# Start-up of a two-layer attention kernel: weight loads issued by ScalarE, two load semaphores, k remainder on VectorE

## The chip, the cores and the metric

One Trainium2 chip. The same program runs on all 8 cores, each on 2 of the 16 sequences, with no traffic between cores. The metric is the device time in microseconds (us) of the slowest core.

## The reference, cut to what matters

```python
# x: (16, 512, 128); ffn = two layers of the block below
x = x + 0.5 * ffn(layernorm(x))
x = x + gated_linear_recurrence(layernorm(x))
x = x + 0.5 * ffn(layernorm(x))

def layer(x, wqkv, qs, ks, wo, lg, lb, w1, b1, w2, b2):
    h = shift_token(x)                       # second half of the channels moved on by a token
    q, k, v = split(h @ wqkv)                # 128 -> 3 * 512, 8 heads of 64
    q, k = l2norm(q) * qs, l2norm(k) * ks
    q, k = rotary_xpos(q, k)
    x = x + local_attention(q, k, v) @ wo    # windows of 64, own and previous
    h = layernorm(shift_token(x)) * lg + lb
    a, g = split(h @ w1 + b1)
    return x + (a * gelu(g)) @ w2 + b2
```

The recurrence needs softplus of a parameter vector `a_param`, once for the whole kernel.

## The kernel before, in words

Work is cut into units (one sequence, one tile of 128 tokens) and pairs (the same tile of both sequences of the core): 2 calls of the feed-forward stack, 2 layers, 4 tiles, 2 sequences, so 32 units and 16 pairs. Every engine has an order written out by hand: the tables `PE_AT`, `ACT_AT`, `POOL_AT`, `DVE_AT` and `SP_AT` (lines 35 to 168) give each stage the places that its instances take in that engine's stream. An engine works through its stream in order, and each stage starts with waits on semaphores, so an instruction that waits holds up all that stands behind it on its engine. `Once` (line 280) drops a wait that the engine has already passed.

The product with `wqkv` is made in three single-precision passes that use a rounded part and a remainder: hi times hi, lo times hi, hi times lo (`times_wqkv`, lines 503 to 508). ScalarE rounds each of the three parts of the weight (q, k, v; `round_part`, line 824, recorded as line 689), and the remainder is a subtraction: for q and k on GpSimd (`rest_part`, line 951), for v on VectorE (`rest_wv`, line 1078). For the second layer ScalarE rounds all three parts in one instruction (`round_next`, line 829) and VectorE subtracts in one instruction of 128x1536 (`rest_next`, line 1090).

The start of the streams, in their order:

- SyncE issues every load: x of tile 0, the identity, weight part q, the small parameters, the rotary table of tile 0, weight parts k and v, x of tile 1, the mask, the rest of the rotary table, x of tiles 2 and 3, then `wo`, `w1`, `w2`, the second layer's rotary table and the gate weights (lines 451 to 468). After the remainders it loads the second layer's `wqkv` into the same buffer (line 471).
- ScalarE: waits for GpSimd's memsets (`set_p`), loads its table, then `round_wq`, `exp_of_a` (for softplus; it waits for VectorE's `least_a`), `copy_y0` of tile 0 (reads the transposed, normalised x out of PSUM), `round_wk`, `hi` of pair 0, `squares` of unit 0, `round_wv`, `norms` of unit 0.
- VectorE: statistics and normalisation of tile 0 (`y_stats`, `y_aggr`, `y_norm`), `least_a` (two instructions on `a_param`, lines 1105 and 1106), `softplus` (one long chain of operations on 128x1, each waiting for the one before, lines 1112 to 1123), `y_stats` of tile 1, `rope_0` (scales the rotary table of tile 0), `y_aggr` of tile 1, `rope_q` of unit 0 (line 984, two instructions), `y_stats` of tile 2, `square_sums` of unit 0, `rope_k` of unit 0, `rest_wv`, `y_norm` of tile 1, `rope_q` of unit 1 and so on. `rest_next` stands between `rope_k` of unit 2 and `rope_q` of unit 3.
- GpSimd: `y_std` of tile 0, `rest_wq`, `lo` of pair 0 (the remainder of the activations), `rest_wk`, `y_std` of tile 1, `rotate_q` of unit 0.
- TensorE: `y0_T` of tile 0 (transposes), `qk` of units 0 and 1, `turn_q` of unit 0, `values` of unit 0, `y0_T` of tile 1.

One semaphore, `load_c`, counts the identity and the small parameters together. `y0_T`, `least_a`, `rope_0`, `rope_1`, `rope_rest`, `half_bias` and `bias_of_w1` all wait for both of them. `bias_of_w1` and `out_proj` both wait on `load_2`, which also counts the gate weights.

Of the kernel before, what the change touches and what calls it, by code (L numbers as in the profile page):

```python
# [9 lines left out]
ALU = mybir.AluOpType  # L10
# [9 lines left out]
INNER = HEADS * DH  # L20
# [81 lines left out]
    UNIT: dict(rotate_q="5 12 22 26 37 44 49 55 68 75 84 92 101 108 116 127 143 151 156 168 177 186 190 199 208 218 224 "  # L102
                  "234 237 244 251 259",
         rotate_k="8 15 24 31 38 46 50 59 69 79 87 97 103 111 118 128 146 154 161 171 179 188 196 203 210 221 225 "
                  "235 242 247 256 262",
         clamp="6 13 23 29 39 45 47 57 71 74 86 93 100 113 119 130 144 150 159 170 182 187 191 198 205 219 227 236 "
               "240 250 257 265",
         refine="9 16 25 32 40 48 54 67 72 78 88 95 102 115 120 131 147 153 166 174 184 189 195 202 213 220 231 238 "
                "241 252 260 266",
         norm_k="10 19 27 34 43 53 56 70 73 80 90 98 104 117 121 132 148 157 167 176 185 192 201 204 216 222 233 "  # L110
                "239 248 253 261 268",
         less_0="18 28 35 41 52 61 64 81 83 89 99 106 112 122 126 136 158 163 172 181 193 206 209 212 223 229 243 "
                "249 258 264 269 272",
         less_1="20 30 36 42 58 62 66 82 85 91 105 107 114 123 129 137 160 164 175 183 194 207 211 214 228 232 246 "
                "254 263 267 271 273"),
    PAIR: dict(lo="2 11 21 33 63 76 94 110 141 149 169 178 197 215 230 245",
         inverse_std="51 60 77 96 109 124 133 142 180 200 217 226 255 270 274 275"),
    BETWEEN: dict(x_std="125 134 139 152",
         weigh="135 140 155 165"),
    NORMS: dict(y_std="0 4 7 17 138 145 162 173"),  # L120
    ONCE: dict(rest_wq="1",
         rest_wk="3",
         rope_rest="14",
         rope_1="65")}
DVE_AT = {
    UNIT: dict(rope_q="8 15 23 28 36 41 48 60 76 80 92 102 115 117 131 143 198 211 218 238 251 258 267 275 280 302 305 "
                "317 321 327 336 346",
         rope_k="12 18 26 35 38 43 53 62 78 83 96 104 116 122 134 147 199 215 226 243 253 264 268 277 286 304 306 "
                "318 322 329 343 347",
         square_sums="10 17 24 32 37 42 51 61 77 82 95 105 114 126 137 156 202 210 219 239 255 263 269 276 284 303 "  # L130
                     "313 319 324 333 337 351",
         row_least_0="21 30 39 46 58 67 70 87 89 100 112 119 129 140 151 170 222 231 248 259 271 283 288 291 308 "
                     "315 325 334 344 348 354 362",
         row_least_1="22 31 40 47 59 68 71 88 93 101 113 120 130 141 152 171 224 232 250 260 272 285 289 294 309 "
                     "316 326 335 345 349 355 363",
         invert="33 44 49 54 72 74 90 98 108 109 127 132 148 153 166 184 235 244 261 265 281 292 296 298 328 330 "
                "339 352 360 364 366 368",
         spread="34 45 50 55 73 75 91 99 110 111 128 133 149 154 172 185 237 246 262 266 282 293 297 301 331 332 "
                "340 353 361 365 367 369"),
    PAIR: dict(residual="52 63 84 103 118 139 160 192 254 274 295 307 338 356 370 374",  # L140
         mid_stats="56 65 85 106 123 142 161 193 256 278 299 311 341 358 371 375",
# [1130 lines left out]
```

## Time and profile before

| | us |
|---|---|
| median of 3 runs | 369.09 |
| lowest, highest | 369.02, 370.9 |
| the profiled execution, its own time | 371.31 |
| its span (core 6, the slowest) | 369.5 |
| spans of the 8 cores | 366.1 to 369.5 |

Busy share of the span on core 6: TensorE matmuls 92%, VectorE 85%, ScalarE 73%, GpSimd 71%. The profiled execution took 1.8 us more than its span, which is what lies around the span. A line number is that of the kernel above; where a helper issues the instruction, all its users carry the helper's line (line 689 is every ScalarE copy, line 530 every transpose), so they are told apart by the names of the tiles.

### The profile page before, as it was taken

The page shows a single profiled execution, that of the slowest core. Times are in us where ns is not written, and L with a number is a line of the kernel's source. Part 1 is how long each engine was busy: PE and PEld are TensorE (multiplying, and loading weights), DVE is VectorE, ACT ScalarE, POOL GpSimd, SP SyncE. Part 2 cuts the span into 40 slices and gives each one's busy share as a digit, 9 for nine tenths or more (in the row PEclk, how much of TensorE's full clock was granted, in tenths as well). Part 3 has the DMA queues.
Part 4 walks back from the last instruction along what each step waited for, and adds up shares of the span by engine and source line. Part 5 has one row for each costly group of instructions (what it writes and reads, how often), then busy time and mean ns, then how long its engine had stood idle before and what let it go on. Part 6 is the DMA issues. An engine that isn't in the chain of part 4 may idle for free.

```text
span 369.5 us, 9923 instructions; the slowest of 8 cores (366.1 to 369.5 us)
## 1 busy us (share of the span) xinstructions
PE 341.4 (92%) x3544; PEld 279.5 (76%) x3544; DVE 315.0 (85%) x1059; ACT 267.9 (73%) x552; POOL 264.1 (71%) x414
## 2 busy tenths in 40 slices
PE   0689999999999999998878699999999999999995
PEld 0458788888888888886655477788888888888873
DVE  2989898889788897888899999999959999887554
ACT  2465785878785878788879778798848896685551
POOL 4699789987877886657258776988965988976220
PEclk9956999999999999999999979999999999999999
DMA  6942130000210101100000211201011013000001
GB/s 151 296 158 50 32 74 14 3 4 8 53 31 20 40 3 31 25 9 1 2 0 0 61 31 29 60 3 31 3 31 31 0 31 90 16 16 4 2 0 57
DMA packets 8865, 13.84 MB, mean 37 GB/s; under 512 B 1264, under 2 KB 3952, under 8 KB 8816
## 3 DMA queue, kind: packets, MB, share of 16 engines
q1 hardware_dynamic: 8816, 13.21, 14.1%
q8 instruction: 28, 0.46, 0.6%
q14 instruction: 21, 0.17, 0.1%
HBM read 5.23 MB, written 0.52 MB: 16 GB/s over the span
## 4 chain that ended last, share of the span: by engine, by line
PE 78%; DVE 15%; issue 2%; DMA 1%; POOL 1%; ACT 1%; SPq 0%; DVEq 0%
PE banks L530 22%; PE banks L615 10%; PE banks L579 8%; PE banks L556 8%; PE banks L595 8%; PE banks L506 6%; PE banks L508 5%; PE banks L507 5%; PE banks L631 5%; DMA small<-in_small 1%; DVE S L1002 1%; DVE rot L984 1%; DVE rsin L984 1%; DVE ss L991 1%; DVE yn L1151 1%
## 5 line engine op out<-in xcount | busy, mean ns | idle before, releaser
L884 POOL TENSOR_TENSOR rot<-rot,rsin 128x512 f32<-128x512 f32 x64 | 82.2, 1287 | 6.1 <-DVE rsin L984 6.0
L1002 DVE CUSTOM_DVE_ANT_0 S<-banks,cst,rn 128x128 f32<-128x128 f32 x256 | 72.2, 346 | 6.2 <-PE banks L557 4.7
L910 POOL TENSOR_TENSOR S<-S,mn 128x512 f32<-128x512 f32 x64 | 66.3, 1042 | 8.1 <-DVE mn L1002 7.5
L506 PE MATMUL banks<-wqkv_hi,hT 128*128 128x512 f32 x96 | 46.0, 479 | 5.8 <-POOL hT_lo L877 3.8
L710 ACT ACTIVATE sq<-banks 128x512 f32<-128x512 f32 x64 | 36.7, 600 | 18.0 <-PE banks L508 16.5
L746 ACT ACTIVATE PT<-banks 128x512 f32<-128x512 f32 x64 | 37.3, 601 | 14.2 <-PE banks L530 14.1
L695 ACT ACT_TABLE_LOAD x35 | 44.9, 1283 | 3.5 <-POOL Va L872 2.9
L984 DVE TENSOR_TENSOR rot<-banks,rope 128x512 f32<-128x512 f32 x64 | 43.6, 681 | 4.0 <-ACT sq L710 1.7
L615 PE MATMUL banks<-mT,w 128*128 128x256 f32 (+1 forms) x192 | 44.9, 384 | 0.9 <-ACT mT L689 0.9
L984 DVE TENSOR_TENSOR rsin<-banks,rope 128x512 f32<-128x512 f32 x64 | 43.5, 679 | 0.0
L530 PE MATMUL banks<-cst,rot 128*128 128x128 f32 x256 | 40.0, 282 | 1.0 <-POOL rot L903 0.8
L530 PE MATMUL banks<-cst,S 128*128 128x128 f32 x256 | 39.4, 283 | 0.9 <-DVE mn L1002 0.7
L508 PE MATMUL banks<-wqkv_lo,hT 128*128 128x512 f32 x96 | 39.8, 415 | 0.0
L991 DVE TENSOR_REDUCE ss<-sq 128x16 f32<-128x1024 f32 x32 | 38.7, 1210 | 1.2 <-ACT sq L710 1.0
L507 PE MATMUL banks<-wqkv_hi,hT_lo 128*128 128x512 f32 x96 | 39.7, 414 | 0.0
L615 PEld LDWEIGHTS banks<-mT,w 128*128 128x128 f32 (+1 forms) x192 | 33.0, 178 | 8.1 <-ACT mT L689 1.4
L556 PE MATMUL banks<-KT,QT 64*64 64x128 f32 x512 | 36.6, 284 | 1.9 <-ACT KT L689 0.9
L530 PEld LDWEIGHTS banks<-cst,rot 128*128 128x128 f32 x256 | 30.9, 145 | 8.3 <-POOL rot L903 3.2
L579 PEld LDWEIGHTS banks<-Va,PT 128*64 128x64 f32 x512 | 32.8, 140 | 5.3 <-issue 4.7
L579 PE MATMUL banks<-Va,PT 128*64 128x65 f32 x512 | 36.7, 227 | 0.0
L579 PE MATMUL banks<-Vb,PT 128*64 128x65 f32 x512 | 36.7, 227 | 0.0
L557 PE MATMUL banks<-KT,QT 64*64 64x128 f32 x512 | 36.7, 285 | 0.0
(127 smaller groups left out, 809.6 us busy)
## 6 DMA issues: line engine op xcount, KB each, us to landing
Va<-Vb SPq DMA_DIRECT2D x56, 130.0 KB, 2.3
w_in<-in_wqkv SPq DMA_DIRECT2D x3, 256.0 KB, 5.8
w_in<-in_wqkv SPq DMA_DIRECT2D x1, 768.0 KB, 7.1
w<-in_w SPq DMA_DIRECT2D x2, 341.0 KB, 8.0
xs<-in_x SPq DMA_DIRECT2D x4, 128.0 KB, 7.6
wo<-in_wo SPq DMA_DIRECT2D x1, 512.0 KB, 6.6
rope<-in_consts SPq DMA_DIRECT2D x1, 512.0 KB, 11.7
out<-xs SPq DMA_DIRECT2D x4, 128.0 KB, 1.8
```

The source lines that it names most:

```text
L506: pe.matmul(o, hi, wqkv_hi[:, u.layer, cols], start=True, stop=False)
L507: pe.matmul(o, lo, wqkv_hi[:, u.layer, cols], start=False, stop=False)
L508: return pe.matmul(o, hi, wqkv_lo[:, u.layer, cols], start=False, stop=True)
L530: m = pe.transpose(banks[bank][:, P * c:P * (c + 1)], chunk, ident)
L556: pe.matmul(o[0:64], q[:, 0:64], ka, start=True, stop=True)
L579: m = pe.matmul(banks[bank][keys, (DH + 1) * h:(DH + 1) * (h + 1)], PT[:, u.par, half, h, keys], v[:, u.seq, u.tile, 4 * half + h, :], sta ...
L615: m = pe.matmul(banks[bank][0:rows, WIDE * n:WIDE * (n + 1)], w1[:, p.layer, HID * n + first:HID * n + first + rows], mT[:, p.par, :], sta ...
L695: act.preload_act_table_set(name)
L884: pool.tensor_tensor(c4[:, heads], c4[:, heads], s4[:, heads, 1::-1, :], ALU.add).then_inc(po_add, 1)
L910: pool.tensor_tensor(s4, s4, least, ALU.subtract).then_inc(po_S, 1)
L984: m = dve.tensor_tensor(buf[:, u.par, 512 * n:512 * (n + 1)].rearrange("p (h d) -> p h d", d=DH), q3, table, ALU.mult)
L1002: m = dve.tensor_tensor_reduce(S[:, u.par, half, h % 4, :], banks[bank_of("scores", u.n, e)][:, P * j:P * (j + 1)], mask, rn[:, u.n % 4, h ...
```

## The change

ScalarE issues the three transfers of the first layer's `wqkv` at the head of its stream, and loads its first table before it waits for `set_p`. SyncE no longer issues them; its order becomes x of tile 0, identity, rotary table of tile 0, small parameters, x of tile 1, and so on, and `w1` is issued ahead of `wo`. The identity gets a semaphore of its own (`load_i`), the small parameters another (`load_s`), and `w1` a third (`load_up`). The k part's remainder moves from GpSimd to VectorE, behind `least_a` and ahead of `softplus`. The second layer's remainder is made by three instructions of 128x512 in the place of one of 128x1536. The order of all other stages on every engine stays as it was: the numbers in the tables of GpSimd and VectorE only move up or down for the stages added and removed, so of those tables the diff below keeps the entries that matter.

```diff
@@ POOL_AT @@
     ONCE: dict(rest_wq="1",
-         rest_wk="3",
-         rope_rest="14",
-         rope_1="65")}
+         rope_rest="13",
+         rope_1="64")}
@@ DVE_AT @@
     ONCE: dict(least_a="3",
-         rest_wv="13",
-         rope_0="6",
-         norm_of_w1="29",
-         softplus="4",
-         rest_next="27"),
+         rest_wv="14",
+         rope_0="7",
+         norm_of_w1="32",
+         softplus="5",
+         rest_wk="4",
+         rest_nq="28",
+         rest_nk="29",
+         rest_nv="30"),
@@ sync @@
-            def load_part(n):
-                cols = slice(INNER * n, INNER * (n + 1))
-                sp.dma_start(w_in[:, cols], wqkv_in[0, :, cols]).then_inc(load_w[n], 16)
...
             load_tile(0)
-            sp.dma_start(cst[:, C_IDENT:C_MASK], consts[:, C_IDENT:C_MASK]).then_inc(load_c, 16)
-            load_part(0)
-            sp.dma_start(small[:], small_in).then_inc(load_c, 16)
+            sp.dma_start(cst[:, C_IDENT:C_MASK], consts[:, C_IDENT:C_MASK]).then_inc(load_i, 16)
             load_rope(0, 0, 1, load_r0)
-            load_part(1)
-            load_part(2)
+            sp.dma_start(small[:], small_in).then_inc(load_s, 16)
             load_tile(1)
...
             load_tile(3)
+            for l in range(LAYERS):
+                sp.dma_start(w1[:, l], w1_in[l]).then_inc(load_up, 16)
             sp.dma_start(wo[:].rearrange("p l c d -> p (l c d)"), wo_in).then_inc(load_2, 16)
-            for l in range(LAYERS):
-                sp.dma_start(w1[:, l], w1_in[l]).then_inc(load_2, 16)
...
-            sp.wait_ge(set_lo, 2)
-            sp.wait_ge(set_lo_v, 1)
+            for n in range(3):
+                sp.wait_ge(set_lo[n], 1)
             sp.dma_start(w_in[:], wqkv_in[1]).then_inc(load_wn, 16)
@@ tensor: qk, values, bias_of_w1, y0_T @@
-                    pe_once.wait_ge(set_lo_next if u.layer else set_lo, 1 if u.layer else n + 1)
+                    pe_once.wait_ge(set_lo_next if u.layer else set_lo[n], n + 1 if u.layer else 1)
-                pe_once.wait_ge(set_lo_next if u.layer else set_lo_v, 1)
+                pe_once.wait_ge(set_lo_next if u.layer else set_lo[2], 3 if u.layer else 1)
-                pe_once.wait_ge(load_2, LOADS_2)
-                pe_once.wait_ge(load_c, LOADS_C)
+                pe_once.wait_ge(load_up, 16 * LAYERS)
+                pe_once.wait_ge(load_s, 16)
             def y0_T(p):
-                pe_once.wait_ge(load_c, LOADS_C)
                 pe_once.wait_ge(dv_yn, p.begun + 1)
+                pe_once.wait_ge(load_i, 16)
@@ scalar @@
+            for n in range(3):
+                cols = slice(INNER * n, INNER * (n + 1))
+                act.dma_start(w_in[:, cols], wqkv_in[0, :, cols]).then_inc(load_w[n], 16)
+            tables(LOG_EXP)
             act_once.wait_ge(set_p, 1)
-            tables(LOG_EXP)
             act.activation(primed[:], zero_col[:], ACT.Exp)
@@ gpsimd @@
-            def rest_part(n):
-                cols = slice(INNER * n, INNER * (n + 1))
-                pool_once.wait_ge(set_hi, n + 1)
-                pool.tensor_tensor(wqkv_lo[:, 0, cols], w_in[:, cols], wqkv_hi[:, 0, cols], ALU.subtract)\
-                    .then_inc(set_lo, 1)
+            def rest_wq(p):
+                pool_once.wait_ge(set_hi, 1)
+                pool.tensor_tensor(wqkv_lo[:, 0, 0:INNER], w_in[:, 0:INNER], wqkv_hi[:, 0, 0:INNER], ALU.subtract)\
+                    .then_inc(set_lo[0], 1)
@@ vector @@
-            def rest_wv(p):
-                cols = slice(2 * INNER, 3 * INNER)
-                dve_once.wait_ge(set_hi, 3)
+            def rest_part(n):
+                cols = slice(INNER * n, INNER * (n + 1))
+                dve_once.wait_ge(set_hi, n + 1)
                 dve.tensor_tensor(wqkv_lo[:, 0, cols], w_in[:, cols], wqkv_hi[:, 0, cols], ALU.subtract)\
-                    .then_inc(set_lo_v, 1)
+                    .then_inc(set_lo[n], 1)
...
-            def rest_next(p):
+            def rest_next(n):
+                cols = slice(INNER * n, INNER * (n + 1))
                 dve_once.wait_ge(set_hi, 4)
-                dve.tensor_tensor(wqkv_lo[:, 1], w_in[:], wqkv_hi[:, 1], ALU.subtract).then_inc(set_lo_next, 1)
+                dve.tensor_tensor(wqkv_lo[:, 1, cols], w_in[:, cols], wqkv_hi[:, 1, cols], ALU.subtract)\
+                    .then_inc(set_lo_next, 1)
```

In `least_a`, `rope_0`, `rope_1`, `rope_rest` and `half_bias` the wait for `load_c` becomes one for `load_s`. In `DVE_AT`, `rest_wk` calls `rest_part(1)` and `rest_wv` calls `rest_part(2)`; `rest_nq`, `rest_nk` and `rest_nv` call `rest_next` with 0, 1 and 2.

## Rows read from the trace of the kernel before

**Rows 1.** Spans of the cores and their mean granted TensorE clock.

```profile
core 0: 366.1 us, clock 0.995
core 1: 368.9 us, clock 0.970
...
core 6: 369.5 us, clock 0.970
```

**Rows 2.** Stretches of core 6: length, PE, PEld, DVE, ACT, POOL busy, PEclk, DMA, GB/s.

```profile
0.00:5.00 5.00, 0.00 (x0) 0.00 (x0) 0.80 (x5) 1.49 (x2) 2.92 (x16) 1.00 0.41 66
5.00:10.00 5.00, 0.69 (x2) 0.29 (x2) 2.51 (x11) 2.02 (x6) 1.65 (x2) 1.00 0.91 255
...
20.00:60.00 40.00, 38.77 (x384) 32.04 (x385) 36.96 (x112) 26.98 (x58) 34.59 (x48) 0.83 0.26 68
```

**Rows 3.** The chain that ended last, core 6: start, us, what.

```profile
2.19 5.34 DMA small<-in_small
...
14.03 0.69 DVE rot L984
```

**Rows 4.** Timeline of core 6, VectorE: start us, us, instruction [idle before <-releaser].

```profile
5.43 0.60 DVE L1151 TENSOR_SCALAR yn<-xs,ymv,yrs 128x128 f32<-128x128 f32 x2 [1.23 <-POOL yrs L925]
7.55 0.15 DVE L1105 TENSOR_SCALAR decay<-small 128x1 f32<-128x1 f32 x1 [1.52 <-DMA small<-in_small]
7.74 0.80 DVE L1106 TENSOR_TENSOR decay<-small,decay 128x1 f32<-128x1 f32 x1
8.81 0.15 DVE L1112 TENSOR_SCALAR decay<-decay 128x1 f32<-128x1 f32 x1 [0.27 <-ACT decay L846]
...
9.19 0.16 DVE L1114 TENSOR_TENSOR decay<-decay 128x1 f32<-128x1 f32 x1
...
11.71 0.73 DVE L1119 TENSOR_TENSOR decay<-decay 128x1 f32<-128x1 f32 x1
...
14.03 0.69 DVE L984 TENSOR_TENSOR rot<-banks,rope 128x512 f32<-128x512 f32 x1
...
18.07 0.68 DVE L1081 TENSOR_TENSOR wqkv_lo<-w_in,wqkv_hi 128x512 fp32r<-128x512 f32 x1
```

**Rows 5.** Timeline of core 6, ScalarE, same columns.

```profile
6.55 0.63 ACT L689 ACTIVATE wqkv_hi<-w_in 128x512 fp32r<-128x512 f32 x1 [2.13 <-DMA w_in<-in_wqkv]
8.57 0.20 ACT L846 ACTIVATE decay<-decay 128x1 f32<-128x1 f32 x1 [1.39 <-DVE decay L1106]
8.68 0.76 ACT L689 ACTIVATE Y<-banks 64x256 f32<-64x256 f32 x2
9.46 0.63 ACT L689 ACTIVATE wqkv_hi<-w_in 128x512 fp32r<-128x512 f32 x1
```

**Rows 6.** Timeline of core 6, GpSimd and TensorE, same columns.

```profile
7.57 0.69 PE L530 MATMUL banks<-cst,yn 128*128 128x128 f32 x2 [7.57 <-DMA small<-in_small]
...
11.15 1.27 POOL L954 TENSOR_TENSOR wqkv_lo<-w_in,wqkv_hi 128x512 fp32r<-128x512 f32 x1
...
11.25 0.79 PE L506 MATMUL banks<-wqkv_hi,hT 128*128 128x512 f32 x1 [2.98 <-POOL hT_lo L877]
...
18.81 0.50 PE L506 MATMUL banks<-wqkv_hi,hT 128*128 128x512 f32 x1 [1.41 <-DVE wqkv_lo L1081]
```

**Rows 7.** Core 6: short stretches (length, PEclk, DMA share, GB/s); landing times of x.

```profile
3.00:3.50 0.50, 1.00 0.66 12
...
DMA to landing us min/median/max: 2.7/7.6/9.2
```

**Rows 8.** Timeline of core 6 around the second layer's remainder, same columns as rows 4.

```profile
33.71 2.33 DVE L1092 TENSOR_TENSOR wqkv_lo<-w_in,wqkv_hi 128x1536 fp32r<-128x1536 f32 x1
...
34.52 1.64 POOL L888 TENSOR_SCALAR ss<-ss 128x16 f32<-128x16 f32 x1
...
38.89 0.35 DVE L1002 CUSTOM_DVE_ANT_0 S<-banks,cst,rn 128x128 f32<-128x128 f32 x1 [1.44 <-PE banks L557]
```

**Rows 9.** One stretch of core 6, TensorE: length, PE busy, PEclk, DMA, GB/s.

```profile
26.00:28.00 2.00, 2.00 (x12) 0.50 0.31 69
```

More of the change, by code:

```diff
@@ L121 @@
+    PAIR: dict(lo="2 10 20 32 62 75 93 109 140 148 168 177 196 214 229 244",
+         inverse_std="50 59 76 95 108 123 132 141 179 199 216 225 254 269 273 274"),
+    BETWEEN: dict(x_std="124 133 138 151",
+         weigh="134 139 154 164"),
+    NORMS: dict(y_std="0 3 6 16 137 144 161 172"),
     ONCE: dict(rest_wq="1",
-         rest_wk="3",
-         rope_rest="14",
-         rope_1="65")}
+         rope_rest="13",
+         rope_1="64")}
 DVE_AT = {
[L126 to L139, printed above, removed]
@@ new lines @@
+    PAIR: dict(residual="55 66 87 106 121 142 163 195 257 277 298 310 341 359 373 377",
+         mid_stats="59 68 88 109 126 145 164 196 259 281 302 314 344 361 374 378",
+         mid_aggr="60 69 89 110 127 147 165 197 260 282 303 315 345 362 375 379",
+         gated="67 82 97 124 138 158 179 209 273 290 313 323 353 376 380 385",
+         result="72 84 100 128 139 161 186 212 276 293 317 326 360 382 384 387"),
+    BETWEEN: dict(x_stats="148 167 191 216",
+         x_aggr="149 168 192 217",
+         x_norm="153 172 194 220",
+         one_less="170 193 219 236",
+         sums_of_gate="160 183 208 230",
+         floor="162 185 210 239",
+         gated_x="171 182 207 232",
+         weigh_2="176 198 223 243",
+         sums="177 199 224 244",
+         state="178 200 226 245",
+         x2="180 203 228 248"),
@@ L166 @@
+    NORMS: dict(y_stats="0 6 10 20 181 204 231 250",
+         y_aggr="1 8 12 21 184 206 233 252",
+         y_norm="2 15 17 26 189 211 237 255"),
+    ONCE: dict(least_a="3",
+         rest_wv="14",
[6 more added lines that the diff above has]
+         rest_nv="30"),
+    LAST: dict(x_after="141 166 190 215 381 383 386 388")}
 SP_AT = {
@@ L386, in build @@
         set_p, set_d, set_b1, set_z, set_y = sem("set_p"), sem("set_d"), sem("set_b1"), sem("set_z"), sem("set_y")
-        set_hi, set_lo, set_lo_v, set_lo_next = sem("set_hi"), sem("set_lo"), sem("set_lo_v"), sem("set_lo_next")
+        set_hi, set_lo_next = sem("set_hi"), sem("set_lo_next")
+        set_lo = [sem(f"set_lo{n}") for n in range(3)]
         set_rope, set_rope_2, set_rope_next, set_gb = (
@@ L939, in rope_1 @@
             def rope_1(p):
-                pool_once.wait_ge(load_c, LOADS_C)
+                pool_once.wait_ge(load_s, 16)
                 pool_once.wait_ge(load_r, LOADS_R)
@@ L1218, in _ @@
                           spread=spread, mid_stats=mid_stats, result=result, x_after=x_after, gated=gated,
-                          residual=residual, mid_aggr=mid_aggr, rest_wv=rest_wv, rope_0=rope_0, rest_next=rest_next,
+                          residual=residual, mid_aggr=mid_aggr, rest_wk=lambda p: rest_part(1), rest_wv=lambda p: rest_part(2),
+                          rope_0=rope_0, rest_nq=lambda p: rest_next(0), rest_nk=lambda p: rest_next(1),
+                          rest_nv=lambda p: rest_next(2),
                           norm_of_w1=norm_of_w1, least_a=least_a, softplus=softplus, x_stats=x_stats, x_aggr=x_aggr,
```

84 lines of the change are left out of this document (37 added, 47 removed).

## The prediction, made before the change was run

> **What bounds the kernel now.** I read the spans of the cores first. Core 6 ends last at 369.5 us with a mean granted clock of 0.970, core 1 is beside it at 368.9 and the same clock, and core 0 needs 366.1 at 0.995 [rows 1]. They run the same program, so some 3 us of the result hang on when TensorE's clock is halved. The table of stretches comes next. In the first 10 us TensorE works 0.69 us, and from 20 to 60 us it is busy for 38.77 of 40 [rows 2]. So the kernel is bound by TensorE's stream once that is fed, and by whatever feeds it before. What the start-up gains or loses, the end should gain or lose; the change touches hardly anything else.
>
> The chain of waits says what feeds it. It runs through the landing of the small parameters (issued at 2.19, 5.34 us) and later through VectorE's rope product of unit 0 at 14.03 [rows 3]. On VectorE's timeline `least_a` starts at 7.55, as soon as `small` is there, `softplus` begins at 8.81, and the rope product stands behind it in the queue [rows 4]. From 8.81 on that queue has no gap as long as an instruction. TensorE waits for it: its product for the values of unit 0, at 18.81, was idle for 1.41 us for the v remainder that VectorE began at 18.07 [rows 4, 6]. Start-up is bound by VectorE's queue and, ahead of that, by `small`.
>
> **ScalarE issues the weight transfers.** SyncE saves three issues; `small` stays fourth in SyncE's queue, so I leave its issue at 2.19. The table load now runs behind three issues and beside the memsets; both lie before 6.55, where ScalarE waited for the q weights anyway [rows 5], cost nothing, and leave it there if the weights come no earlier.
>
> **Identity and small parameters apart.** `y0_T` waited until 7.57 for `small` [rows 6], while its input was written from 5.43 to 6.03 [rows 4]. It can now run at 6.1. Its reader gains almost nothing: `copy_y0` (8.68) stands on ScalarE behind `exp_of_a` (8.57), which waits for `least_a` and so for `small` [rows 5]. The split semaphore moves the transpose off the wait, and the queue order puts the wait back one step later.
>
> **When does `small` land?** It landed at 7.53 [rows 3]. Early end: x of tile 0 took 2.7 us from issue to landing [rows 7], which would give 2.19 + 2.7 = 4.9. Late end: the two queues share bandwidth. By 5.00 us 66 GB/s had moved 330 KB, then 255 GB/s [rows 2]. SyncE's queue up to `small` holds 128 + 64 + 128 + 137.5 = 457.5 KB. With an equal share for ScalarE's queue that is 915 KB, at 5.0 + 585/255 = 7.3; with all 768 KB of the weights it is 1,225.5 KB, at 8.5. The same reckoning gives 6.0 for before (585.5 KB), where it was 7.5, so a landing may trail by 1.5 us, to 10.0. Against that, the stretch in which almost nothing moved, 12 GB/s from 3.00 to 3.50 [rows 7], came when the weights were first read, and these start 1 us earlier. I take 7.5, the row of the transfer itself and nearly the equal share.
>
> **The k remainder on VectorE.** It leaves GpSimd, where it took 1.27 us from 11.15 [rows 6], while TensorE was at the q product that began at 11.25; at most a few tenths of TensorE's wait go, and VectorE is later than that anyway. What it costs is its place. It stands between `least_a` and `softplus` and waits for `round_wk`, which ScalarE does behind `exp_of_a` and `copy_y0`, at 9.46 to 10.09 [rows 5]. So VectorE, which went on at 8.81, now stands still until 10.1, works 0.68 us (the v remainder of the same shape [rows 4]) and starts `softplus` at 10.8: **+2.0 us**. Behind it wait `y_stats` of tile 1, `rope_0` and `rope_q` of unit 0, and behind those GpSimd's rotation and TensorE's turns. One thing comes back. An operation on 128x1 took 0.16 us at 9.19 and 0.73 at 11.71 [rows 4], the latter while GpSimd was at the k remainder [rows 6]. With that gone, -0.6. Sum **+1.4 us**.
>
> The Trainium skill (SBUF — State Buffer, Who interferes with whom) says that a VectorE instruction with two SBUF inputs and a GpSimd instruction that reads SBUF exclude one another. The trace agrees with the 0.73 against 0.16.
>
> **What of it reaches the end.** Core 6 has TensorE at half clock and fully busy from 26 to 28 us [rows 9]. If such stretches stay where they are while the work slides 1.4 us back, that much work leaves the slow clock, and half of it, 0.7 us, comes back. The bounds are 0 and -0.7; I take -0.3, since on cores like core 0 there is nothing to give. Start-up: **+1.1 us**, between -0.5 (rival B) and +3.6 (the landing at 10.0).
>
> **Three pieces for the next remainder.** One instruction took 2.33 us at 33.71; three of 0.68 [rows 4] are 2.0, so up to 0.4 us of VectorE. GpSimd's operation on 128x16 beside it took 1.64 [rows 8], and may now get in between. But VectorE's next wait, 1.44 us before 38.89, is for TensorE [rows 8]: cover for all of it. I take 0, with 0.4 as the bound. By the rule just named GpSimd would be let in after each piece, again without a gain on the path. The new order of `w1` and `wo` and the narrower waits of `bias_of_w1` cost and give nothing: TensorE shows no wait there. The other renamed waits are on things that are long there.
>
> **Sum.** The profiled execution took 371.31 (span 369.5), 2.2 above the median of 369.09. On its own time the forecast is 371.31 + 1.1 = 372.4; against the median, **370.2 us**. I call half a per cent, 1.85 us, the least that can be told from no change.
>
> **Rivals.**
> A, the forecast: VectorE's queue takes the place of the wait removed; 370.2. For it speaks that the order on the queues is fixed, whatever the transfers do.
> B: `small` lands early, by 5 us, as a queue without the weights might let it. Then `copy_y0` waits for the transposes (6.03 + 0.69, so 6.8), `round_wk` starts 0.78 later and ends at 8.2, the k remainder at 8.9, and `softplus` starts at 8.9 instead of 8.81: +0.1 - 0.6 = -0.5, so 368.6, and with the pieces 368.2. Even with the transfer for nothing there is no large gain. Against it: the bandwidth in [rows 2] is shared.
> C, the slower side: the weights crowd out `small`. If each DMA engine takes from the two queues in turn, row by row, SyncE's queue has 256 + 128 + 128 + 128 = 640 rows up to the end of `small` and ScalarE's only 384, all of them gone first: landing at 8.5, 1.0 later than now, and the whole chain with it, 370.2 + 1.0 = 371.2. It decides from a landing about 0.8 us later than now. The Trainium skill (DMA: Bandwidth & Descriptors, Queues, rings and completion order) says that an engine takes turns between the queues packet by packet, which is this case; the same page (Issuing engines are not separate DMA queues) says that issuing from several engines saves only issue time, which speaks against this part of the change.
> D: the clock falls otherwise. If no core gets the long half-clock stretches of cores 1 and 6, 2 us or more go (369.5 against cores near 367), and with B's start the time is 366.5.
> The change not doing what it says (weights no earlier although ScalarE issues them) leaves A as it is.
>
> **How the numbers follow.** A 0.52, of which I put 0.10 beyond 370.9, where its unknown terms reach; B 0.22, all within half a per cent; C 0.17, slower; D 0.09, of which 0.06 is faster. Faster 0.06, same 0.42 + 0.22 + 0.03 = 0.67, slower 0.27. The range reaches down to 367.6, past B with its pieces and a bit of D, and up to 371.9, past C and a landing still later; about 0.15 is left out.
>
> **What would show it.** A is right if `softplus` starts 3 us or more after `least_a`, with an idle time before the k remainder that ScalarE's rounding ends, and if the first rope product stands near 15.4 on core 6. The split is right if the first transposes start near 6.1 and ScalarE still waits for `least_a`. `small` landing before 6 gives B, after 8.3 gives C. The pieces: three instructions of 0.68 and GpSimd's 128x16 near 0.25. The forecast falls if `softplus` is late and the end isn't, which would mean slack behind 25 us that I haven't seen, or if the first rope product comes before 14.

## The result and the profile after

The change makes the kernel slower: 373.35 us in the median against 370.02 us for the kernel before on the same chip. The ratio is 1.0085 with an interval of 1.0055 to 1.0115, so +3.1 us (+2.0 to +4.3), outside the half per cent that the prediction called no change. In many executions of this and all kernels below, that of before among them, the cores of one die ran at a lower clock; the ratios leave those out, where no ratio stands too few were left, and rows and spans shown are those of undisturbed dies (the starts in the table below are of all eight cores).

The forecast was 370.2. Its profiled execution looks closer than it was, 372.77 against 372.4 forecast: the profiled execution of before was 2.2 above its median through cores 1 and 6 at a clock of 0.970 [rows 1], and no core of the one after has that. Compare the cores instead. Spans of the kernel after:

```profile
core 0: 370.7 us, clock 0.982
core 1: 371.0 us, clock 0.990
...
core 6: 370.6 us, clock 0.986
```

Before, six cores of eight lay between 366.1 and 367.5; after, all eight lie between 370.2 and 371.0. The mean went from 367.3 to 370.6, with a mean clock of 0.986 and 0.984. It isn't the clock: the cores with a clock of 0.988 to 0.991 span 366.2 to 367.5 in this execution of before, and 369.4 to 371.0 in the executions of after that the ratio rests on. The loss isn't the same on every core, though. Cores 1 and 6, which had 0.970 before and 0.990 and 0.986 after, lost 2.1 and 1.1 us, the others 3.4 to 4.6. So most of it is work that starts later. The stretches of core 1 (columns as in rows 2) say where to look:

```profile
0.00:5.00 5.00, 0.00 (x0) 0.00 (x0) 0.26 (x2) 1.86 (x3) 2.37 (x14) 1.00 0.54 136
5.00:10.00 5.00, 0.69 (x2) 0.29 (x2) 2.36 (x8) 0.25 (x1) 2.17 (x3) 1.00 0.87 226
```

More arrives in the first 5 us (136 GB/s against 72 on the same core before; 134 against 75 in the mean of the cores), and yet less is done: ScalarE has 0.25 us of work from 5 to 10 where it had 2.42 on this core, and 2.02 on core 6 [rows 2]. The chain of waits of core 1 begins with the transfer of `small`, now 7.46 us long (5.34 before [rows 3]):

```profile
2.18 7.46 DMA small<-in_small
```

VectorE's timeline on core 1, columns as in rows 4:

```profile
4.80 0.49 DVE L1128 BATCH_NORM_STATS2 yst<-xs 128x6 f32<-128x128 f32 x2 [3.94 <-DMA xs<-in_x]
...
6.80 1.53 DVE L1152 TENSOR_SCALAR yn<-xs,ymv,yrs 128x128 f32<-128x128 f32 x2 [1.23 <-POOL yrs L925]
9.67 0.15 DVE L1106 TENSOR_SCALAR decay<-small 128x1 f32<-128x1 f32 x1 [1.33 <-DMA small<-in_small]
9.86 0.16 DVE L1107 TENSOR_TENSOR decay<-small,decay 128x1 f32<-128x1 f32 x1
11.60 0.69 DVE L1080 TENSOR_TENSOR wqkv_lo<-w_in,wqkv_hi 128x512 fp32r<-128x512 f32 x1 [1.59 <-ACT wqkv_hi L686]
12.21 0.15 DVE L1113 TENSOR_SCALAR decay<-decay 128x1 f32<-128x1 f32 x1
...
15.24 0.16 DVE L1120 TENSOR_TENSOR decay<-decay 128x1 f32<-128x1 f32 x1
...
16.99 0.69 DVE L983 TENSOR_TENSOR rot<-banks,rope 128x512 f32<-128x512 f32 x1
```

ScalarE's, same core:

```profile
0.72 1.45 ACTq L847 DMA_DIRECT2D w_in<-in_wqkv  x3
2.21 1.28 ACT L692 ACT_TABLE_LOAD   x1 [2.21 <-issue]
3.50 0.20 ACT L850 ACTIVATE primed<-zero_col 128x1 f32<-128x1 f32 x1
4.62 0.63 ACT L686 ACTIVATE wqkv_hi<-w_in 128x512 fp32r<-128x512 f32 x1 [0.92 <-DMA w_in<-in_wqkv]
10.05 0.20 ACT L843 ACTIVATE decay<-decay 128x1 f32<-128x1 f32 x1 [4.80 <-DVE decay L1107]
10.16 0.76 ACT L686 ACTIVATE Y<-banks 64x256 f32<-64x256 f32 x2
10.94 0.63 ACT L686 ACTIVATE wqkv_hi<-w_in 128x512 fp32r<-128x512 f32 x1
```

GpSimd's q remainder and TensorE's first transposes, same core:

```profile
6.73 1.26 POOL L953 TENSOR_TENSOR wqkv_lo<-w_in,wqkv_hi 128x512 fp32r<-128x512 f32 x1
```

```profile
8.39 0.69 PE L527 MATMUL banks<-cst,yn 128*128 128x128 f32 x2 [8.39 <-DVE yn L1152]
```

Three things are to be seen. `small` lands at 9.64, 2.1 us later than in [rows 3]. The q weights come 1.9 us earlier (4.62 against 6.55 [rows 5]), which helps little, since ScalarE then waits 4.80 us for `least_a`. It does take GpSimd's q remainder out of `least_a`'s way: the second instruction takes 0.16 on every core, 0.57 in the mean before. And the k remainder waits 1.59 us for the rounding that stands behind `exp_of_a` and `copy_y0`, with `softplus` and the rope product behind it.

### The profile page after: what moved, and what is told of

It reads as the page before. It is cut to its first block, busy times and chain, and to the rows that moved or that the text cites. A ratio compares the mean times of both kernels' runs of the same rounds, so it can differ in the third digit from the quotient of the medians.

```text
span 371.0 us, 9928 instructions; the slowest of 8 cores (370.2 to 371.0 us)
## 1 busy us (share of the span) xinstructions
PE 336.6 (91%) x3544; PEld 274.7 (74%) x3544; DVE 316.5 (85%) x1062; ACT 268.2 (72%) x552; POOL 262.7 (71%) x413
## 2 busy tenths in 40 slices
DMA packets 8865, 13.84 MB, mean 37 GB/s; under 512 B 1264, under 2 KB 3952, under 8 KB 8816
## 4 chain that ended last, share of the span: by engine, by line
PE 72%; DVE 19%; issue 3%; DMA 2%; POOL 2%; ACT 1%; SPq 0%; DVEq 0%
PE banks L527 20%; PE banks L612 10%; PE banks L576 8%; PE banks L592 8%; PE banks L553 7%; PE banks L503 5%; PE banks L628 5%; PE banks L505 4%; PE banks L504 4%; DVE S L1001 2%; DVE ss L990 2%; DVE rot L983 2%; DVE rsin L983 2%; DMA small<-in_small 2%; DVE yn L1152 1%
## 5 line engine op out<-in xcount | busy, mean ns | idle before, releaser
L503 PE MATMUL banks<-wqkv_hi,hT 128*128 128x512 f32 x96 | 45.1, 470 | 6.9 <-POOL hT_lo L877 4.6
L527 PE MATMUL banks<-cst,rot 128*128 128x128 f32 x256 | 38.8, 276 | 2.3 <-POOL rot L884 1.3
L553 PE MATMUL banks<-KT,QT 64*64 64x128 f32 x512 | 35.7, 279 | 1.8 <-ACT KT L686 1.0
L527 PEld LDWEIGHTS banks<-cst,rot 128*128 128x128 f32 x256 | 29.8, 141 | 9.5 <-POOL rot L903 3.1
L576 PE MATMUL banks<-Va,PT 128*64 128x65 f32 x512 | 35.9, 224 | 0.0
L576 PE MATMUL banks<-Vb,PT 128*64 128x65 f32 x512 | 35.9, 224 | 0.0
L576 PEld LDWEIGHTS banks<-Va,PT 128*64 128x64 f32 x512 | 32.0, 137 | 5.1 <-issue 4.9
L554 PE MATMUL banks<-KT,QT 64*64 64x128 f32 x512 | 35.6, 279 | 0.0
```

The lines of the kernel that those rows point to most:

```text
L503: pe.matmul(o, hi, wqkv_hi[:, u.layer, cols], start=True, stop=False)
L527: m = pe.transpose(banks[bank][:, P * c:P * (c + 1)], chunk, ident)
L553: pe.matmul(o[0:64], q[:, 0:64], ka, start=True, stop=True)
L576: m = pe.matmul(banks[bank][keys, (DH + 1) * h:(DH + 1) * (h + 1)], PT[:, u.par, half, h, keys], v[:, u.seq, u.tile, 4 * half + h, :], sta ...
```

## The experiments

One profiled execution of each kernel gave the times in this table: the start of an instruction, in us, as the mean over the eight cores. "x" is the first statistics of tile 0, "small" is `least_a`, "turns" the first transposes, "rope" the first rope product of VectorE, "rope of unit 3" the fourth q product, behind the next layer's remainder. The ratio is that of the kernel's time, which is its slowest core's, to that of before.

The last column takes all cores instead of the slowest: the span of a core in us, averaged over all executions of the kernel, less the same average of before on the same chip. Its standard error is about 0.1 us (0.2 for e4, 0.3 for e16). For after it is 370.4 less the 367.3 of the one execution of before beside it whose cores are on record; less before's averages in the other series, 366.7 to 367.1, it would be +3.3 to +3.8.

| kernel | x | small | turns | rope | rope of unit 3 | ratio, 95% interval | mean span |
|---|---|---|---|---|---|---|---|
| before | 3.37 | 7.28 | 7.30 | 13.69 | 34.82 | 1 | 0 |
| after | 4.61 | 9.26 | 8.20 | 16.58 | 38.69 | 1.0085, 1.0055 to 1.0115 | +3.2 |
| e1, SyncE issues | 3.49 | 7.26 | 6.15 | 15.23 | 37.65 | 1.0062, 1.0038 to 1.0085 | +2.39 |
| e2, k remainder on GpSimd | 5.41 | 9.45 | 9.00 | 15.40 | 37.61 | 1.0053, 1.0027 to 1.0080 | +2.33 |
| e3, both | 3.53 | 7.35 | 6.18 | 13.84 | 35.91 | 1.0017, 0.9996 to 1.0038 | +0.96 |
| e4, softplus late | 5.19 | - | 8.77 | 14.59 | 36.77 | 1.0185, 1.0159 to 1.0212 | +6.02 |
| e5, small second | 4.52 | 7.99 | 8.94 | 16.48 | 38.91 | 1.0119, 1.0067 to 1.0171 | +3.88 |
| e6, k and v held back | 4.89 | 8.86 | 8.49 | 16.36 | 38.63 | none | +3.55 |
| e7, softplus spread | 3.41 | - | 6.07 | 13.32 | 35.06 | 1.0039, 1.0016 to 1.0062 | +1.42 |
| e8, pieces only | 3.34 | 7.33 | 7.35 | 13.87 | 35.85 | 1.0018, 0.9986 to 1.0050 | +0.89 |
| e9, one piece | 4.63 | 9.12 | 8.22 | 16.43 | 37.64 | 1.0075, 1.0048 to 1.0101 | +2.92 |
| e10, q alone | 4.43 | 7.93 | 8.03 | 15.60 | 37.87 | 1.0078, 1.0050 to 1.0106 | +3.22 |
| e11, e1 + softplus ahead | 3.17 | 6.81 | 5.83 | 13.40 | 35.73 | 1.0012, 0.9993 to 1.0030 | +0.65 |
| e12, before + small first | 4.18 | 6.70 | 6.88 | 13.29 | 34.42 | 1.0010, 0.9989 to 1.0031 | -0.04 |
| e13, after + softplus ahead | 5.14 | 9.50 | 8.72 | 15.36 | 37.53 | none | +2.43 |
| e14, e11 + one piece | 3.47 | 7.46 | 6.13 | 13.74 | 34.39 | 0.9993, 0.9971 to 1.0016 | -0.27 |
| e15, e14 + small first | 4.18 | 6.85 | 7.03 | 13.73 | 34.40 | none | -0.24 |
| e16, softplus in the gaps | 5.00 | 3.05 | 8.11 | 13.22 | 34.17 | none | -0.59 |

How far do starts differ between kernels that load alike? With all weights on SyncE's queue in their old places (before, e1, e3, e8, e11, e14) `small` is there at 6.81 to 7.46 and x at 3.17 to 3.53; with the queues of after (after, e2, e9, e13) `small` at 9.12 to 9.50 and x at 4.61 to 5.41. A difference of half a microsecond between two single kernels can be chance, the one between these two groups is not.

**e1: the weights back on SyncE's queue**, in their old places; ScalarE's table load comes first again.

```diff
@block.sync
+            load_part(0)
-            load_rope(0, 0, 1, load_r0)
             sp.dma_start(small[:], small_in).then_inc(load_s, 16)
+            load_rope(0, 0, 1, load_r0)
+            load_part(1)
+            load_part(2)
@block.scalar
-            for n in range(3):
...
-                act.dma_start(w_in[:, cols], wqkv_in[0, :, cols]).then_inc(load_w[n], 16)
```

> The changed kernel with one part undone: SyncE issues the three weight transfers again, in their old places; the k remainder stays on VectorE. Theory 1 (two terms that add: the small parameters land 2.1 us later because the weights share the DMA engines with them, and the k remainder's place in VectorE's queue costs about 1.4 us): small lands near 7.5 us, the first rope product stands near 15.2, and the time is before + 1.0 to 1.5 us, a ratio of 1.003 to 1.004. Theory 2 (only the queue's order costs): the time stays at before + 3.1 us. Theory 3 (only the landing costs): before + 0.

The edit also puts the rotary table back behind `small`. With the q weights ahead of it SyncE's queue holds 585.5 KB up to `small` instead of 457.5, so its own queue doesn't bring it forward. x and `small` are back where they were in before. On core 6:

```profile
7.27 0.15 DVE L1110 TENSOR_SCALAR decay<-small 128x1 f32<-128x1 f32 x1 [1.33 <-DMA small<-in_small]
...
9.67 0.69 DVE L1084 TENSOR_TENSOR wqkv_lo<-w_in,wqkv_hi 128x512 fp32r<-128x512 f32 x1 [2.05 <-ACT wqkv_hi L693]
10.28 0.15 DVE L1117 TENSOR_SCALAR decay<-decay 128x1 f32<-128x1 f32 x1
```

`small` comes 2.0 us earlier than in the kernel after, the first rope product only 1.35: VectorE's wait for the rounding stays, and is even longer. The two queues explain a part of the loss. The time missed what was expected: +2.3 us instead of 1.0 to 1.5, as the third part below wasn't known yet.

**e2: the k remainder back on GpSimd**, behind the q one, in the kernel after.

```diff
 POOL_AT ONCE
+         rest_wk="2",
 DVE_AT ONCE
-         rest_wk="4",
@block.gpsimd
-            def rest_wq(p):
+            def rest_wqk(n):
...
```

> The changed kernel with the other part undone: the k remainder is back on GpSimd behind the lo of pair 0; ScalarE still issues the weight transfers. Theory 1: small lands at 9 to 9.7 us, softplus starts 1.3 us after least_a as before, the first rope product stands near 15.6, and the time is before + 1.7 to 2.1 us, a ratio near 1.005. Theory 2: before + 0. Theory 3: before + 3.1.

On core 6 `softplus` follows `least_a` at once, though GpSimd's work at the k remainder shows again, as 0.73 at 13.23:

```profile
9.90 0.16 DVE L1108 TENSOR_TENSOR decay<-small,decay 128x1 f32<-128x1 f32 x1
10.33 0.15 DVE L1114 TENSOR_SCALAR decay<-decay 128x1 f32<-128x1 f32 x1 [0.27 <-ACT decay L843]
...
13.23 0.73 DVE L1121 TENSOR_TENSOR decay<-decay 128x1 f32<-128x1 f32 x1
```

The first rope product comes 1.18 earlier than in the kernel after, and the ratio falls to 1.0053. So the place of the k remainder is a second part.

**e3: both of these at once.** What stays of the change is the split of identity and `small`, and the three pieces.

> Both parts undone; what is left of the change are the separate semaphores of identity and small parameters, w1 ahead of wo, and the next layer's remainder in three pieces. Theories 1, 2 and 3 alike: before + 0, between -0.4 (the pieces) and +0.2. If it is clearly slower than before, one of the small edits costs, which none of the theories has.

The first rope product is at 13.84, 0.15 behind before, and the transposes at 6.18. The four kernels make a square. At the first rope product ScalarE's issues cost 1.56 (e3 to e2) or 1.35 (e1 to after), the k remainder's place 1.39 (e3 to e1) or 1.18 (e2 to after); in the time they cost 0.36 or 0.23% and 0.45 or 0.32%, differences about as wide as their uncertainty. The mean spans are sharper: 1.37 us for ScalarE's issues (e2 less e3), 1.43 for the place (e1 less e3). Neither hides the other. But at the rope product of unit 3, e3 is still 1.09 behind before, and its mean span 0.96: something between costs a third part.

**e4: softplus put late.** In the kernel after, `least_a`, `exp_of_a` and `softplus`, whose result is read much later, run at 70 to 85 us.

```diff
-         exp_of_a="1",
+         exp_of_a="64",
-    ONCE: dict(least_a="3",
+    ONCE: dict(least_a="61",
-         softplus="5",
+         softplus="78",
```

> The changed kernel with least_a, exp_of_a and softplus moved to about 65 to 85 us, where nobody needs their result yet (first use near 170 us). The small parameters then gate nothing ahead of the first rope table. Theory 1: copy_y0 goes right behind its transposes (near 8.9), the first rope product stands near 14, about 3 us earlier than in the changed kernel, and the time is within 0.5 us of before or up to 1 us under it. Rival (VectorE is so full from 60 to 168 us that its 4 us chain costs there what it cost at the start): no gain over the changed kernel, before + 3.

The theory missed, and the rival that was named was too low: it is the slowest of all. The first rope product comes 2.0 earlier, at 14.59, and it does not pay. Core 1 of this kernel, then of the kernel after, in the stretch where `softplus` now stands:

```profile
75.00:90.00 15.00, 13.09 (x152) 10.78 (x152) 14.10 (x60) 10.28 (x22) 10.26 (x15) 1.00 0.01 2
90.00:110.00 20.00, 18.98 (x171) 15.52 (x170) 16.02 (x58) 13.46 (x27) 14.11 (x24) 0.83 0.13 28
```

```profile
75.00:90.00 15.00, 15.00 (x189) 12.64 (x182) 13.04 (x52) 12.18 (x25) 13.08 (x17) 1.00 0.01 2
```

TensorE was busy for all 15 us and now stands still for 1.9. Behind that, from 90 to 110 us, its granted clock falls to 0.83, the mean of a stretch partly at half clock; cores 3 and 7 show 0.87 and 0.88 there. Core 6 lost 3.0 us in the first stretch and kept its clock, so the clock is only a part of the cost. Some 5 us of VectorE in one piece, in its fullest stage, cost more than at the start.

**e5: small second in SyncE's queue**, ahead of the identity.

```diff
             load_tile(0)
+            sp.dma_start(small[:], small_in).then_inc(load_s, 16)
             sp.dma_start(cst[:, C_IDENT:C_MASK], consts[:, C_IDENT:C_MASK]).then_inc(load_i, 16)
             load_rope(0, 0, 1, load_r0)
-            sp.dma_start(small[:], small_in).then_inc(load_s, 16)
```

> The changed kernel with the small parameters issued right behind x of tile 0, ahead of the identity and the rotary table. If small is late because it stands behind others in a queue that gets only part of the bandwidth (theory 1), it lands near 6.5 us instead of 9.3, the first rope product then waits for the transposes of x instead (they started at 8.4) and stands about 1 us earlier than in the changed kernel, near 15.6; time before + 1.9 to 2.3 us. If something else makes the first landings late whatever the order, small stays at 9 and the time at before + 3.1.

It missed: `small` came only 1.3 us earlier. The identity came later for it, the transposes are at 8.94, and the rope product moved by 0.1 instead of 1. The time, +1.9 to 2.3 us expected, is at 1.0119, no better than after.

**e6: k and v weights held back** until ScalarE's first `Exp` is done, near 3.5 us.

```diff
+            load_part(0)
             tables(LOG_EXP)
             act_once.wait_ge(set_p, 1)
             act.activation(primed[:], zero_col[:], ACT.Exp)
+            load_part(1)
+            load_part(2)
```

> The changed kernel with only the q weights issued at the head of ScalarE's stream; the k and v weights are issued by ScalarE behind its primed activation, near 3.7 us. Theory 1: it is the 512 KB of k and v that push small back, so small lands near 7.7 us, and the kernel is like the one with SyncE's issues, before + 2.0 to 2.4 us. If the q weights alone do it, small stays near 9 and the time at before + 3.

It missed, with 8.86 for `small` instead of 7.7. ScalarE issued k and v at 2.94 to 3.76, still well ahead of `small`'s last byte. There is no ratio for it; its mean span is 3.55 above before's, about that of after.

**e10: q alone on ScalarE's queue**, k and v on SyncE's, behind `small`.

```diff
@block.sync
+            for n in (1, 2):
...
+                sp.dma_start(w_in[:, cols], wqkv_in[0, :, cols]).then_inc(load_w[n], 16)
@block.scalar
+            act.dma_start(w_in[:, 0:INNER], wqkv_in[0, :, 0:INNER]).then_inc(load_w[0], 16)
```

> The changed kernel with only the q weights issued by ScalarE; SyncE issues the k and v weights behind small, nearly as before. If the DMA engines take the two queues in turn, row by row (x, identity, table and small are 640 rows, the q weights 128), the q weights are gone while x is still under way and nothing of k and v is ahead of small: x lands near 4.0, small near 7.3, first rope product near 15.2, time before + 2.0 to 2.6 us. If it is the q weights beside x that set everything back, small stays near 9 and the time at before + 3.

With one of three transfers on the second queue `small` is 0.65 behind before, with three 1.98. That is the direction of turns between two queues: by the end of `small`, at row 640 of SyncE's queue, ScalarE's has had its 384 rows if it holds them, and only the 128 of q if it doesn't. In e5 `small` ends at row 384, which again lets all 384 past. The Trainium skill (DMA: Bandwidth & Descriptors, Queues, rings and completion order) has the engine alternate between queues by packets. The landings here don't settle how the two queues share: up to `small`, turns by row let 713 KB pass in e10 and 1,034 KB in e5, equal shares of the bytes 713 and 531, and it came at 7.93 and 7.99. x is 1.06 behind with q alone and 1.24 to 2.04 with all three, for twice the rows beside it. The expectation (x near 4.0, `small` near 7.3, the rope product near 15.2) missed by about half a microsecond each. The time, 1.0078, shows no gain over the kernel after, though `small` and the rope product come earlier.

**e8: the three pieces alone**, in the kernel before. **e9: one piece** in the kernel after.

```diff
-            def rest_next(p):
+            def rest_next(n):
+                cols = slice(INNER * n, INNER * (n + 1))
                 dve_once.wait_ge(set_hi, 4)
-                dve.tensor_tensor(wqkv_lo[:, 1], w_in[:], wqkv_hi[:, 1], ALU.subtract).then_inc(set_lo_next, 1)
+                dve.tensor_tensor(wqkv_lo[:, 1, cols], w_in[:, cols], wqkv_hi[:, 1, cols], ALU.subtract)\
+                    .then_inc(set_lo_next, 1)
```

> The kernel before with the next layer's remainder in three instructions and nothing else changed. My prediction had 0, with -0.4 us as the bound. The kernel with both parts undone was at a ratio of 1.0017: if the pieces are what costs there, this one is at before + 0.3 to 0.7 us; if it is the split semaphores or the order of the late loads, at 0.

> The changed kernel with the next layer's remainder in one instruction again. The account so far: the changed kernel's start is 2.9 us late at the first rope product, and the three pieces take 3.3 us of VectorE where one took 2.1 to 2.35, because GpSimd's rotation gets in between. By it this kernel is 0.7 to 1.0 us under the changed one, before + 2.2 to 2.6 us, a ratio of 1.006 to 1.007, and the fourth unit's rope product comes 1.0 to 1.2 us after the end of the third unit's less than now. If the pieces are hidden by a later wait (as I had predicted), the time stays at before + 3.2.

Core 2 of before, VectorE and GpSimd:

```profile
32.63 2.09 DVE L1092 TENSOR_TENSOR wqkv_lo<-w_in,wqkv_hi 128x1536 fp32r<-128x1536 f32 x1
```

```profile
33.07 2.79 POOL L884 TENSOR_TENSOR rot<-rot,rsin 128x512 f32<-128x512 f32 x1
...
36.16 1.28 POOL L884 TENSOR_TENSOR rot<-rot,rsin 128x512 f32<-128x512 f32 x1
```

Core 2 of e8, VectorE and GpSimd:

```profile
31.78 3.31 DVE L1093 TENSOR_TENSOR wqkv_lo<-w_in,wqkv_hi 128x512 fp32r<-128x512 f32 x3
```

```profile
32.22 1.72 POOL L884 TENSOR_TENSOR rot<-rot,rsin 128x512 f32<-128x512 f32 x1
34.02 0.58 POOL L888 TENSOR_SCALAR ss<-ss 128x16 f32<-128x16 f32 x1
34.57 1.64 POOL L884 TENSOR_TENSOR rot<-rot,rsin 128x512 f32<-128x512 f32 x1
```

This is the third part. With one instruction GpSimd's rotation, 1.28 by itself, is held up and takes 2.79. With three it takes 1.72 and gets in between, and VectorE needs 3.31 instead of 2.09. The rope product of unit 3 comes 1.03 later in e8 than in before, and 1.05 earlier in e9 than in after. On the time of the slowest core neither is resolved (0.18 and 0.10%), but the mean span of e8 is 0.89 above before's: nearly all of it reaches the end.

**e11: e1 with softplus ahead of the k remainder.** **e13**: the same exchange in the kernel after.

```diff
-         softplus="5",
-         rest_wk="4",
+         softplus="4",
+         rest_wk="5",
```

> The kernel with SyncE's issues (before + 2.3 us, first rope product at 15.2 on average) with the k remainder on VectorE behind softplus instead of ahead of it. If the place in the queue is what costs, VectorE no longer stands still for ScalarE's rounding: softplus goes on 0.3 us after least_a, the first rope product stands at 14.0 to 14.4 us, and 0.9 us or so of the 2.3 go. TensorE's k product then waits for the remainder until 13.5, where before it had it at 12.4, but VectorE is the later one. If 0.68 us more on VectorE is what costs, wherever it stands, nothing goes.

> The changed kernel with softplus ahead of the k remainder on VectorE and nothing else changed. If the three costs add, 1.5 to 1.9 us of the 3.1 go: before + 1.2 to 1.6 us, first rope product near 15.1 instead of 16.6. If the late landing of small covers the place (VectorE would have waited anyway), less than 0.7 goes.

```profile
8.29 0.15 DVE L1117 TENSOR_SCALAR decay<-decay 128x1 f32<-128x1 f32 x1 [0.27 <-ACT decay L850]
...
12.02 0.68 DVE L1084 TENSOR_TENSOR wqkv_lo<-w_in,wqkv_hi 128x512 fp32r<-128x512 f32 x1
...
13.54 0.69 DVE L987 TENSOR_TENSOR rot<-banks,rope 128x512 f32<-128x512 f32 x1
```

On core 6 of e11, above, the same remainder on the same engine has no wait ahead of it, and the rope product stands at 13.54 instead of 15.05. The ratio goes from 1.0062 (e1) to 1.0012. So the cost was the place in the queue, not the engine. Some of the gain is chance: `small` came 0.45 earlier than in e1 (0.63 on core 6) with nothing changed in the loads. From `small` to the first rope product the means are 7.97 in e1, 6.59 in e11 and 6.49 in e3, so behind `softplus` the k remainder costs 0.1. In e13 the rope product gained 1.2 in the same way, and its mean span, 2.43 above before's where 1.2 to 1.6 had been expected, is about that of e2, where the same part is undone on GpSimd.

**e14: e11 with one piece.** Of the change it keeps the split semaphores, `w1` ahead of `wo`, and the k remainder on VectorE.

> SyncE issues the weights, the k remainder stands on VectorE behind softplus, the next layer's remainder is one instruction; kept are the split semaphores and the order of w1 and wo. From e11 (before + 0.4) less the pieces (0.7): before - 0.3 us, between - 0.8 and + 0.3; first rope product near 13.5, the fourth unit's near 34.6.

The ratio is 0.9993: with all three parts gone nothing is left of the loss, and there is no gain that the time shows either (its mean span is 0.27 shorter). The transposes at 6.13 (7.30 before) brought nothing, as ScalarE still reads them behind `exp_of_a`.

**e12, e15: small first in SyncE's queue**, in before and in e14. **e7, e16**: two more ways to take `softplus` out of the start, one step at a time: e7 in 16 steps from 65 to 155 us in e3, e16 in e15, in the gaps of the first 12 us, with `exp_of_a` ahead of the first rounding and the k remainder on GpSimd.

> The kernel before with one line moved: the small parameters are the first transfer of SyncE's queue, ahead of x of tile 0. If small gates the start in the kernel before as well (the wait that the change tried to get rid of), small lands near 4, x near 4.3, copy_y0 goes at 7.5 instead of 8.3, softplus ends 1 us earlier, the first rope product stands at 12.4 to 12.9 instead of 13.7, and the time is before - 0.8 to - 1.3 us. If x, now second, becomes as late as small was, no gain.

> e14 with small as SyncE's first transfer. If the start-up passes on to the end, 0.3 to 0.5 us under e14: before - 0.4 to - 1.0 us.

> Both parts undone, and least_a, exp_of_a and softplus out of the start: least_a at about 65 us, and softplus cut into 16 single steps spread over VectorE's stream from 65 to 155 us. The late softplus in one piece cost about 5 us where it stood; if that was because one chain of 4 us held up a queue without slack, single steps of 0.2 us fit between its waits and cost about nothing, the first rope product stands at 12 to 12.7 us (x of tile 1 lands then), and the time is before - 1 to - 2 us. If every microsecond on VectorE costs there, before + 2.

> small first; VectorE does least_a and the 16 steps of softplus in its idle time before x of tile 0 lands, while GpSimd takes the roots, and while TensorE transposes; exp_of_a is ScalarE's first work and hi of pair 0 stands ahead of round_wk; the k remainder is on GpSimd, the next layer's remainder in one instruction. The first rope product then waits for nothing but x of tile 1 and the q product, 11.3 to 12.3 instead of 13.7. If the start-up goes through to the end one to one, before - 1.2 to - 2.2 us; if something behind 20 us takes it back, less than 0.5 is left.

None beats before clearly, where gains of 0.4 to 2.2 us had been expected. e12 wins 0.4 at both rope products and nothing in the time or the mean span: x, now second in the queue, comes 0.8 later. In e7 the first rope product gains 0.5 over e3, and the ratio is the worse one, 1.0039 (mean span +1.42 against +0.96), probably because the steps are then spent where TensorE is full; no run separates that. In e16 `small` is there at 3.05, but x is late, the transposes stand at 8.11, and the start-up hangs on them; 0.5 us is won at the rope product, and its undisturbed cores span 365.2 to 366.9, about those of e14 (365.7 to 367.3). What waits behind `small`, VectorE's queue and x each allow about half a microsecond before the next one binds.

## Why the prediction was wrong

**The step that failed is where `small` lands.** The prediction worked out 8.5 for turns row by row, and 10.0 with the 1.5 us by which the landing of before had trailed its own reckoning. Then it took 7.5, "the row of the transfer itself". But that row belonged to a queue without a rival, and is no evidence for a shared one. Measured: 9.26 in the mean, 1.98 later than before; the first rope product stands at 16.43 on core 6, where the prediction's sign was 15.4. e1 and e10 show the second queue as its cause, and e3 to e2 prices it at 1.56 us of the first rope product. The landing itself is 2.10 later in that pair; 0.58 comes back because the second instruction of `least_a` no longer runs beside GpSimd's q remainder (0.73 in e3, 0.16 in e2), which the prediction didn't have. The trail had to be added to the kernel after as it was there in before. When `small` landed in before, 330 + 255 x 2.5 = 970 KB had moved [rows 2, 3], 390 KB more than stood ahead of it. With 1,225 KB ahead and the same surplus, at the rates that the kernel after shows, it lands at 5 + (1,615 - 680)/226 = 9.1. The surplus isn't fixed: on core 6 of e10 some 1,350 KB had moved where 713 stood ahead (124 GB/s up to 5 us, 254 from there to 7.9). So such a reckoning is good to a microsecond, which is enough to tell 9 from 7.5. Rival C had the mechanism, with 8.5 and a time of 371.2.

**The pieces were put at 0, with a gain as their only bound.** Both halves failed. The prediction named GpSimd's operation as what would get in between, and did not count what that does to VectorE: 3.3 us instead of 2.1 to 2.3. And the 1.44 us before 38.89 was no cover, for the rope product of unit 3 stands behind the pieces and ahead of that wait. That wait was read on the wrong core: 1.41 to 1.44 us stand there on cores 1 and 6 of before, whose clock was 0.970, 0.41 on core 7, and nothing on the other five. Its signs failed too: the three pieces take 3.31 and more, not 0.68 each, and the operation on 128x16 takes 0.58, not 0.25. Measured: +1.0 at that rope product, 0.9 in the mean span (e8 to before), and 0.4 to 0.7 us in pairs of times whose intervals overlap (e9 to after, before to e8, e14 to e11).

**The place of the k remainder was right.** The forecast was +2.0 - 0.6 = +1.4 us; e3 to e1, with unmoved transfers, is +1.39. On core 1 of the kernel after VectorE could have begun `softplus` near 10.3, 0.27 behind `exp_of_a` as in [rows 4], and began it at 12.21: 1.9. The last step is 0.16 instead of 0.73, as forecast. With the loads of the kernel after (e2 to after) the place costs 1.18, within the spread of `small` between two kernels. The wait for ScalarE's rounding, the first sign named, is there (1.59); `softplus` begins 2.5 us after `least_a`, not 3.

**The split of the semaphores was right** in its worth, nothing, for the reason given. Its transposes near 6.1 are there in e1, e3 and e14, but not in the kernel after (8.20). There x is 1.24 later, and since the q weights now come at 4.62, GpSimd's q remainder runs beside `y_norm`, which takes 1.53 instead of 0.60.

**The start-up passes on to the end**, as the first paragraph said. The first rope product is 2.89 later, that of unit 3 3.87, the time about 3.1 with an interval of 2.0 to 4.3, the mean span 3.2 to 3.8. Whether half-clock stretches gave some back (-0.3 in the forecast) is not shown: cores 1 and 6 lost less than the others, and their granted clock from 20 to 60 us was 0.96 and 0.93 instead of 0.84 and 0.83, but that is one execution of each kernel. In the mean spans the parts are 1.4 (ScalarE's issues), 1.4 (the place of the k remainder) and 0.9 (the pieces), together 3.7, which is the loss. The time pairs give the same, 0.30% + 0.38% + 0.16%, 3.1 us, but each of these differences is no larger than its uncertainty or little more.

Set in the forecast's own sum, the two steps change it from 1.1 to 1.1 + 1.6 + 0.4 to 0.9, so 372.2 to 372.6 for 370.2. The range was narrower than the working behind it: a landing at 10.0 was worked out as +3.6, which is 372.7, and the range ended at 371.9, a landing at 9.2 with the pieces at 0. The landing alone brings the sum to that bound, and the pieces carry it past.

**What stays open**: how the DMA engines share between the two queues, and why x is nearly as late with one transfer beside it as with three; why e5, with `small` 1.3 earlier, is not faster than after; why e10, with `small` 1.3 and the rope product 1.0 earlier than in the kernel after, shows no better time, and why the 0.4 us of e12 at unit 3 don't reach the end. Differences under 0.3% are within these intervals.

## What to carry to other kernels

Moving transfers to a second queue changes above all which of them come first: here more bytes arrived in the first 5 us, and the one transfer that gated the start came 2 us later. Before doing it, list what stands in the old queue and who waits for it, and let the transfer on which most depends keep its head start. On an in-order engine, an instruction that has to wait goes behind those that are ready: the same subtraction cost 1.4 us ahead of a 4-us chain and nothing behind it. And an estimate needs the same correction that the kernel before needed in its own reckoning; a row from a queue with no second one beside it is a lower bound, not the likely value.

## What the runs showed of the hardware

Three 128x512 subtractions on VectorE took 3.3 us beside GpSimd's rotation, and one of 128x1536 took 2.1: the long instruction ran through and GpSimd's rotation waited (2.79), while between the three pieces the rotation got its turn (1.72). It isn't only instructions with two full inputs that are held: `y_norm`, 128x128 with a column of scale and of mean, took 1.53 for its two beside a GpSimd subtraction, and 0.60 without. The Trainium skill (SBUF — State Buffer, Who interferes with whom) names the same for `tensor_scalar` in its two-port modes, and has whichever starts first keep the ports for its whole instruction; these rows agree with it. An early second queue makes the first 5 us carry 134 GB/s instead of 75 in the mean of the cores, and still the small transfer of the other queue lands 2 us later. A chain of small VectorE instructions that cost 4 us at the start cost more at 80 us, where TensorE, full before, was idle for 1.9 to 3.0 us on every core, and on three cores was then granted 0.83 to 0.88 of its clock over the next 20.
